# Two stages of a decoder kernel made one: 4-bit weight round trip in the weights' own order beside the attention, on eight Trainium2 cores

## The diff under test

The first two stages become one, `stage_layer_0`, with lists written out by hand for each engine and no barrier between. The weights are read once, in their own order: each of the three as 128 rows of 1408 columns, 22 blocks of 64 in a row. So a block's maximum, inverse and scale are a column each, and products with them are broadcasts; the selection matmuls, their tables and the turned copies of the weights go. The 15 steps of a weight are done over all 1408 columns, in 45 instructions on VectorE, and added in three banks (512, 512, 384 columns) by three matmuls each; blocks whose maximum is zero are put right by a further product. ScalarE copies the sums out (`levels`). The scalers' group statistics want 88 rows of 32, so maxima and scales both go through DRAM. The finished weights are turned by TensorE (`turn_up`, `turn_down`) and widened by ScalarE. Six products of 1408 columns by block values are left; four of them stand on GpSimd:

```diff
+        def scale_weights(e, m):
+            e.wait_ge(s_inv, m + 1)
+            e.tensor_tensor(blocks(scaled[:, m]), blocks(w4[:, m]), inv[:, m, :, None].to_broadcast([P, BLOCKS, NB]),
+                            ALU.mult).then_inc(s_scaled, 1)
+
+        def back(e, m):
+            e.wait_ge(s_scl, 16)
+            e.wait_ge(s_lev, len(CHUNKS) * (m + 1))
+            e.tensor_tensor(blocks(w4[:, m]), blocks(scaled[:, m]), scl[:, m, :, None].to_broadcast([P, BLOCKS, NB]),
+                            ALU.mult).then_inc(s_back, 1)
...
+            scale_weights(e, 1)
+            e.wait_ge(s_n, NT)
+            e.wait_ge(s_late, 32)
+            for t in range(NT):
+                ins = e.tensor_tensor(core.x[:, t, :], core.x[:, t, :], bo[:], ALU.add)
+            ins.then_inc(s_bo, 1)
+            scale_weights(e, 2)
+            back(e, 0)
+            back(e, 1)
+            inverse_root(1)
+            inverse_root(2)
...
+            def step(n):
+                m, k = divmod(n, LEVELS)
+                if k == 0:
+                    e.wait_ge(s_scaled, m + 1)
+                if n >= RING:
+                    e.wait_ge(s_acc, n - RING + 1)
+                side = (ALU.is_lt, -NF4_STEP[k]) if NF4[k + 1] <= 0 else (ALU.is_ge, NF4_STEP[k])
+                e.tensor_scalar(steps[:, n % RING, :], scaled[:, m], NF4_FROM[k], side[1], side[0], ALU.mult)\
+                    .then_inc(s_put, 1)
```

In the rotary stage the third bank of scores becomes the bank of the turned groups, and the values are summed after each unit of four heads:

```diff
-    S_BANKS, T_BANKS, AV_BANK, RING_BANK = (0, 1, 5) if rope else (0, 1), (2, 3), 4, 6
+    S_BANKS, T_BANKS, AV_BANK, TURN_BANK, RING_BANK = (0, 1), (2, 3), 4, 5 if rope else 4, 6
...
-                if p == 1 and group_of(slot - LAG - 1) is not None:
-                    values(group_of(slot - LAG - 1))
+                if p == 1 and 0 <= slot - LAG - 1 < NU:
+                    values(slot - LAG - 1)
```

More of the change, by code:

```diff
@@ L1105 @@
+NHA = 16
+HDA = D // NHA
+PLACES = 6
+PITCH = (1 + PLACES) * HDA
+HV = 32
 class CrossInputs:
@@ new lines, in _ @@
+            turn("att", norm, (s_no, 4))
+            accumulate(33)
+            accumulate(34)
+            e.wait_ge(s_late, 32)
+            e.wait_ge(s_aT, 1)
+            project("out", wo, normT)
+            accumulate(35)
+            turn_up(0, 0)
+            turn("x1", core.x, (s_add, 1))
+            accumulate(36)
+            turn_up(1, 0)
+            accumulate(37)
+            mix()
+            accumulate(38)
+            turn_up(0, 1)
+            turn_up(1, 1)
+            for n in range(39, 43):
+                accumulate(n)
@@ new lines, in low_h @@
+            def low_h(f):
+                n = size(f)
+                e.wait_ge(s_hh, f + 1)
+                e.tensor_tensor(hL[0:n, f, :], h[0:n, f % 2, :], hH[0:n, f, :].bitcast(F32), ALU.subtract).then_inc(s_hl, 1)
+            e.wait_ge(s_x, 16)
+            moments(0, None)
+            normalise(0, s_n)
+            absmax(0)
+            inverse(0)
+            scale_weights(e, 0)
+            take(0)
+            step(0)
+            absmax(1)
+            take(1)
+            remainder(0)
@@ new lines, in _ @@
+            step(1)
+            inverse(1)
+            step(2)
+            remainder(1)
+            low(0)
+            step(3)
+            take_values()
+            low(1)
+            step(4)
+            cross_bias()
+            step(5)
+            cross_maxima()
+            for n in range(9):
+                maxima(n)
+                step(n + 6)
+            cross_normalise()
+            for n in range(9, 12):
+                maxima(n)
+                step(n + 6)
+            absmax(2)
@@ new lines, in _ @@
+            for n in range(12, 16):
+                maxima(n)
+                step(n + 6)
+            step(22)
+            group_sums()
+            step(23)
+            inverse(2)
+            step(24)
+            step(25)
+            step(26)
+            step(27)
+            divide(0)
+            step(28)
+            step(29)
+            step(30)
+            divide(1)
+            step(31)
+            group_scales()
+            step(32)
+            step(33)
+            divide(2)
@@ new lines, in _ @@
+            for n in range(34, 38):
+                step(n)
+            divide(3)
+            step(38)
+            step(39)
+            step(40)
+            add()
+            step(41)
+            e.wait_ge(s_add, 1)
+            moments(1, None)
+            step(42)
+            step(43)
+            centre()
+            step(44)
+            add_mixed()
+            moments(2, s_x2)
+            normalise(2, s_n2)
+            e.wait_ge(s_xh, 1)
+            e.tensor_tensor(xL[:], normT[:], xH[:].bitcast(F32), ALU.subtract).then_inc(s_xl, 1)
```

1174 lines of the change are left out of this document (665 added, 509 removed).

## What the kernel has to compute

```python
def _layernorm(x, eps=1e-05): return (x - mean(x)) / sqrt(var(x) + eps)
# L0_attn: qkv = x @ w_qkv.T + b_qkv; 16 heads of 16; softmax(q k.T / 4) v; @ w_out.T + b_out
# L0_xattn: attention = softmax((ctx Wq.T + bq)(ctx Wk.T + bk).T); x_m = x.T @ attention
# L0_ffn: silu(x @ w1.T) * (x @ w2.T) @ w3.T, each w after nf4_roundtrip
def nf4_quantize(w):
    blocks = flat.reshape(n_blocks, 64)
    scalers_1 = max(abs(blocks), axis=1)
    centered = scalers_1 - scalers_1.mean()
    sb = centered.reshape(nsb, 32)
    qf = 256.0 / (2.0 * max(abs(sb), axis=1))
    q_scalers = clip(round(sb * qf), -128, 127)
    idx = argmin(abs(blocks / scalers_1 - NF4))   # 16 levels
def nf4_dequantize(...):
    return NF4[idx] * (q_scalers / qf + scaler_mean)
```

## Baseline

| | |
|---|---|
| runs | 414.25, 415.2, 416.03 us; median 415.2 |
| profiled execution | 414.7 us, span of its slowest core 412.9 |
| TensorE, matmul | 317.7 us busy, 77% |
| VectorE | 238.8 us, 58% |
| ScalarE | 182.2 us, 44% |
| GpSimd | 87.6 us, 21% |
| DMA | 34.34 MB, mean 83 GB/s |

### Profiler output for the unedited kernel

One profiled execution on the slowest core, in us unless ns is written; L12 is line 12 of the kernel. 1 busy time (PEld: TensorE's weight loads), 2 busy tenths in 40 slices (PEclk: granted clock), 3 DMA queues, 4 the chain that ended last, 5 costly groups with the idle time before them and its releaser, 6 DMA issues. The chain is left out here.

```text
span 412.9 us, 5671 instructions; the slowest of 8 cores (401.8 to 412.9 us)
## 1 busy us (share of the span) xinstructions
PE 317.7 (77%) x1960; PEld 236.7 (57%) x1960; DVE 238.8 (58%) x581; ACT 182.2 (44%) x367; POOL 87.6 (21%) x102
## 2 busy tenths in 40 slices
PE   1618799997566699597267897749689999769996
PEld 0407575634365587475144333337479999658885
DVE  3587998784333269534866850124777665287641
ACT  1134435503432397734343567301255655387541
POOL 1240000000000044700600000011357555113221
PEclk9967999999557599979555868776899999969999
DMA  6980000000830300000699300008300000089200
GB/s 152 201 203 9 2 0 3 2 0 7 256 131 1 89 0 2 1 2 0 194 295 353 134 2 2 0 4 364 134 1 2 2 0 2 1 268 385 111 2 13
DMA packets 14736, 34.34 MB, mean 83 GB/s; under 512 B 4250, under 2 KB 8138, under 8 KB 13588
## 3 DMA queue, kind: packets, MB, share of 16 engines
q1 hardware_dynamic: 14708, 33.98, 25.9%
HBM read 33.79 MB, written 0.16 MB: 82 GB/s over the span
## 5 line engine op out<-in xcount | busy, mean ns | idle before, releaser
L1004 PE MATMUL ps<-nf_steps,a_ident 128*128 128x352 bf16 (+1 forms) x165 | 33.9, 338 | 4.4 <-DVE ffn_up L1083 3.5
L98 POOL TENSOR_TENSOR row_rstd<-row_var,minus_half 128x2 f32<-128x2 f32 x6 | 4.2, 701 | 111.0 <-DVE row_var L88 111.0
L2103 ACT ACTIVATE a_prob<-ps,a_nmax 128x256 f32<-128x256 f32 x32 | 14.9, 470 | 23.8 <-DVE a_nmax L2169 23.8
L1004 PEld LDWEIGHTS ps<-nf_steps,a_ident 128*128 128x128 bf16 x165 | 15.2, 100 | 16.7 <-DVE ffn_up L1083 5.5
L649 DVE TENSOR_REDUCE x_nmax<-ps 128x2 bf16<-128x512 f32 x32 | 19.9, 684 | 7.4 <-PE ps L401 7.4
L1530 PE MATMUL ps<-m_ln_T,m_win 128*128 128x262 f32 x80 | 22.2, 428 | 0.0
L1073 DVE TENSOR_SCALAR nf_steps<-ffn_up 128x352 bf16<-128x352 bf16 x120 | 20.4, 243 | 0.0
L1781 DVE SCALAR_TENSOR_TENSOR m_acc<-ps,m_conv_w,m_acc 128x256 f32<-128x256 f32 x40 | 17.7, 478 | 4.6 <-ACT m_acc L1687 4.2
L548 ACT ACTIVATE x_probT<-ps 128x512 f32<-128x512 f32 x32 | 17.4, 595 | 6.0 <-PE ps L420 5.6
L2185 DVE TENSOR_TENSOR a_probT_low<-ps,a_probT_high 128x512 fp32r<-128x512 f32 x16 | 11.1, 692 | 15.4 <-ACT a_probT_high L2130 15.2
L1966 POOL TENSOR_TENSOR a_prob<-a_prob,a_inv 128x512 f32<-128x512 f32 x16 | 17.2, 1074 | 10.0 <-DVE a_inv L2176 10.0
(11 more groups left out here) (390 smaller groups left out, 904.6 us busy)
## 6 DMA issues: line engine op xcount, KB each, us to landing
e_we<-in_experts SPq DMA_DIRECT2D x3, 1536.0 KB, 13.3
a_wq<-in_a_wq SPq DMA_DIRECT2D x8, 512.0 KB, 14.7
a_wo<-in_a_wo SPq DMA_DIRECT2D x8, 512.0 KB, 15.3
a_wq<-in_experts SPq DMA_DIRECT2D x2, 1536.0 KB, 10.2
a_wo<-in_experts SPq DMA_DIRECT2D x2, 1536.0 KB, 19.0
m_win<-in_m_winT SPq DMA_DIRECT2D x2, 1024.0 KB, 10.6
a_wk_wv_rot<-in_experts SPq DMA_DIRECT2D x1, 1536.0 KB
nf_pickU<-in_nf_pickU SPq DMA_DIRECT2D x1, 1152.0 KB
```

The lines of the kernel that those rows point to most:

```text
L1004: e.matmul(ps[:, self.SUM_BANK, 0:w], self.ident16[:], self.steps[:, n % RING4, 0:w], start=(k == 0), stop=(k == self.LEVELS - 1), skip_gr ...
L2103: e.activation(prob[:, n % PR, j, :], heads(ps[:, SCORES[n % 2], :])[:, j, :], ACT.Exp, bias=nmax[:, n % 2, j:j + 1], accum_out=rsum[:, n ...
```

## Timing with the edit

The kernel now needs 8.7% less time.

The changed kernel takes **383.4 us** (median of four runs, 378.3 to 389.2); beside it the kernel before took 414.7. In two of its four runs the cores of one die ran at a lower granted clock (0.82 to 0.84 for 0.88 to 0.89) and the time was 388 to 389 us; over the other two the ratio is **0.913 (0.908 to 0.917)**, and the profiled execution took 378.9 us with a span of 377.1. A second measurement gave 380.5 us and 0.917 (0.914 to 0.920). I had said 383 (371 to 396), worked out as 382.7 for a profiled execution: the time lies in the range. That the median agrees to 0.4 us is luck, since it lies halfway between two runs at 378 to 379 and two at 388 to 389; the profiled execution is 3.8 us under the forecast.

The account below looks back on a forecast made before the run. TensorE and VectorE bound the first attention, a chain of waits the cross attention. Merged stage 30 us less (103 for 133.2), rotary 2 less: span 412.9 - 32 = 380.9, profiled 382.7, forecast 383 us, range 371 to 396.

Parts of the forecast that it names:

- Start: Merged stage up to the first head's maximum: query taken at 12.9 us, 5.2 earlier, first maximum at 31 for 37.98.
- Maxima: Merged stage, 16 head maxima with level steps on VectorE: 19.9 us, ending at 51, with 1.09 us per head on TensorE.
- Neither has slack: Maxima phase: TensorE needs 1.09 us per head, the same as VectorE, so both are full.
- Probabilities: Last maximum to residual addition: TensorE's 21.4 us set it, VectorE's 15.8 fit beside; addition at 74 for 98.1.
- Price of a GpSimd product: One product of 1408 bf16 columns on GpSimd: taken as 2.9 us, floor 2.4, ceiling 3.7.
- Tail: Merged stage's end: scales back at 71, GpSimd's two products done at 76.8, mix at 80, last addition 100.8 before hand-overs.
- step 41: Tail: a level step that holds VectorE's own queue, with the moments behind it, while centring ends at 80 us.
- Rotary: Rotary stage: halved value groups gain about 4 us, giving up the third score bank costs up to 3; taken as -2.
- Dear GpSimd: Rival: GpSimd's bf16 products cost 5 us or more and hold both full engines, 391 to 400 us; chance 0.20.
- the slower case: Rival: each GpSimd product takes over 13.6 us, so the gain of 32 us is gone; chance 0.02.
- the stalled TensorE: Rival: TensorE stalls in order and drops to 1.2 GHz, 16 us more, 398 to 402 us; chance 0.07.
- No hold: Rival: GpSimd products slip between PSUM reductions, holding nothing; merged stage ends by 93 to 96, 370 to 374 us; chance 0.12.

Follow-up runs that it names:

- experiment 6: Changed kernel with VectorE writing only 704 of 1408 columns from the ninth level step on, levels wrong: 389.1 us, maxima phase 17.1 for 18.5.
- experiment 8: Changed kernel with two products back on VectorE, three rotary score banks, second weight's scaling and third absolute maximum ahead of the first head: 382.0 us.
- experiment 7: Changed kernel with TensorE adding the third bank only for a weight's first and last step, levels wrong: 391.5 us, last maximum to output product's end 20.5 for 22.3.
- experiments 1: Changed kernel with all four GpSimd products of 1408 columns put on VectorE: median 386.4 us, profiled span 375.1, no ratio.
- experiment 2: Changed kernel with only the two products that multiply weights back moved from GpSimd to VectorE: ratio 0.905 to the kernel before, span 373.6 us.

## Afterwards

### Why the prediction was right, and where it wasn't

The profiled execution came 3.8 us under the sum: 2.3 of them in the merged stage (32.3 for 30), 1.3 in the rotary stage (3.3 for 2) and 0.2 in stages that I left at nothing.

**Start, right in sum.** Query taken 13.62 for 12.9: VectorE waited 2.9 us for the first 4-bit weight, and its maximum, inverse and scaling stand ahead of the query's addition, which I hadn't counted. First maximum 29.9 for 31. The hold was there as foreseen, 2.35 us on one remainder (3.03 for 0.68) and 0.5 each on the two instructions behind it.

**Maxima, right in the main.** 18.5 for 19.9: a head and a step together cost 1.03 us from start to start and not 1.09. "Neither has slack" was half right: experiment 6 shows VectorE setting the phase and experiment 8 TensorE 0.1 us behind it over the whole phase, for a reason that wasn't in the working, the wait for three copies between two weights.

**Probabilities, right.** TensorE's 21.4 with its hand-overs is 22.3 to the output product's end, and experiment 7 confirms who sets it. That the divisions and scales fit beside it is right; scaling the third weight on VectorE changed nothing (22.56 and 22.57 us in experiments 1 and 2).

**Price of a GpSimd product, right.** 2.69 us; I took 2.9 between 2.4 and 3.7. The Trainium skill's (GPSIMD Engine Reference, Elementwise) 2.6 cycles an element gave an estimate of 3.1 us for two f32 inputs; this bf16 weight with a broadcast f32 column measured 2.69, so the measurement decides.

**Tail, the step that failed, within a time that came out right.** I wrote that the mix would be "held by a weight's turn that waits for GpSimd" at 77 and the inverse root queued behind both products. The scales were back at 67.1 and not 71 (they left at 62.1, the way took 4.9 us for 5.9), GpSimd was done at 72.4, and nothing in TensorE's list waited for it. What it did hold was the other side: VectorE's last step and the residual addition behind it, 1.95 us on the path (experiment 2 gives back 1.63). The hold was in my working for the start and as "step 41", but I looked for it behind the addition; on seven cores it began ahead of it, and only core 6 has it at step 41 as well. The middle was then 4 us earlier than forecast (mixed addition 77.4 for 81.6), and the end gave most of it back: gatings and hidden blocks 8.4 us for 7.2, down product and addition 5.9 for 3.6. On core 1 the down product's second half ran at the low clock (granted 0.50 from 97 to 101 us); on five cores VectorE waited 3.9 us for it and not 5.2 to 5.3. So the 100.8 without hand-overs came out as 101.0 by misses of opposite sign, which is luck, and the 2 us for hand-overs on top (103) weren't needed.

**Rotary, right on the slowest core, with the wrong bounds.** -3.3 for -2 within -4 to +3. The bank cost 3.8 us ahead of the first exponential (15.7 for 12.0), more than the 3 that I had as its most. The halves gave more as well: from first to last exponential 26.3 us for 31.0, and 2.4 behind it. About half of these 7.1 us is clock: in the kernel before the third pair and the output product ran at 1.2 GHz on core 1 (first two lines), and not on core 0 (last two):

```profile
256.74 3.64 PE L438 MATMUL ps<-x_probT,x_v_b 128*32 128x256 f32 x32
269.31 3.56 PE L473 MATMUL ps<-x_wo,x_ln_nT 128*128 128x256 f32 x8 [0.73 <-issue]
...
250.78 1.93 PE L438 MATMUL ps<-x_probT,x_v_b 128*32 128x256 f32 x32
261.42 1.97 PE L473 MATMUL ps<-x_wo,x_ln_nT 128*128 128x256 f32 x8 [0.73 <-issue]
```

Core 0 takes 3.3 us less over these two, and its stage was 73.9 us long. That is all of core 1's net gain: on the three cores of before at 73.9 the bank cost 3.1, the halves gave 2.9, and nothing was won. So the forecast came true on the slowest core because that core had lost time to the clock.

**Rivals.** Dear GpSimd (5 us) and the slower case (13.6) are out by the 2.69, the stalled TensorE by a granted clock of 1.00 from 30 to 74 us. "No hold" gave 370 to 374 us; the kernel with that hold removed from the tail ran at 0.905 of before, about 375, but by moving the work and not because nothing was held.

### What to carry to other kernels

Work moved to an idle engine isn't free if its instructions hold those of the busy one: price it by what the busy engine can't do meanwhile (here 2.3 us of hold for 1.6 of work), and look for what is queued behind the held instruction. Ask of a resource that an edit gives up, such as a PSUM bank, whether the edit needs it: unit values worked as well with the old bank. Work placed beside a wait (the absolute maximum beside the copies between two weights) costs next to nothing, and costs again once it is moved. Where one core's gain is read, look at the others: here the rotary stage won 3.3 us on one core and nothing on three.

### What the runs showed of the hardware

- GpSimd and VectorE took turns by whole instructions at the start, for VectorE products with two SBUF inputs too. VectorE's remainder ends at 21.63, the first of GpSimd's two bias additions at 22.2, VectorE's part at 22.77, the second addition at 23.35, VectorE's step at 23.73. Each stretched by about half a microsecond (1.21 us for 0.68, 1.17 for 0.70 each of GpSimd's two, 1.04 for 0.52). Behind a GpSimd product of 2.7 us VectorE lost 2.3 us, behind two 4.7.
- GpSimd's product of 1408 columns took 2.69 to 2.70 us alone and 5.32 a pair, up to 5.65 where a VectorE step came between; the same on VectorE 1.62.
- From the first head's maximum to the residual addition the eight cores agree within 0.01 us in experiment 2; what differs between cores is the arrival of the first transfers and where the granted clock falls.
